# Clipping weight tiles at two places of a slot, and taking K's head sums from TensorE

**Profile.** One profiled execution on the slowest core, in us unless ns is written; L12 is line 12 of the kernel. 1 busy time (PEld: TensorE's weight loads), 2 busy tenths in 40 slices (PEclk: granted clock), 3 DMA queues, 4 the chain that ended last, 5 costly groups with the idle time before them and its releaser, 6 DMA issues.

```text
span 1981.8 us, 33501 instructions; the slowest of 8 cores (1963.1 to 1981.8 us)
## 1 busy us (share of the span) xinstructions
PE 1666.1 (84%) x11058; PEld 917.3 (46%) x11058; DVE 1396.8 (70%) x2250; ACT 1030.1 (52%) x1812; POOL 154.5 (8%) x201
## 2 busy tenths in 40 slices
PE   0469988986776777665699999999999999999997
PEld 0145655654444444442344454444445444444543
DVE  3357877877677676753587877778787777878774
ACT  2266777876565656651345444454544445454442
POOL 0001111111101011110000000000000000000000
PEclk9789999988888888877799999999999999999998
DMA  7357888885575565669201011010101101010100
GB/s 231 111 181 229 278 284 287 276 278 189 186 235 183 179 215 183 206 162 243 90 22 43 25 40 43 22 43 23 43 22 43 43 23 43 22 44 22 43 22 22
DMA packets 76345, 241.90 MB, mean 122 GB/s; under 512 B 8720, under 2 KB 26256, under 8 KB 71696
## 3 DMA queue, kind: packets, MB, share of 16 engines
q1 hardware_dynamic: 75456, 236.09, 36.5%
q0 software_dynamic: 720, 3.67, 1.4%
HBM read 200.93 MB, written 42.47 MB: 123 GB/s over the span
## 4 chain that ended last, share of the span: by engine, by line
PE 60%; DVE 15%; issue 7%; ACT 7%; DMA 6%; SPq 3%; POOL 1%; DVEq 1%; ACTq 0%; POOLq 0%
PE F L764 22%; PE F1a L746 11%; PE F1b L746 11%; PE KO L573 6%; DVE s_wmk L953 2%; DMA s_E<-lts 2%; DVE s_wqo L957 2%; PE TPb L728 2%; PE TPa L728 2%; SPq L462 2%; PE QBa L588 2%; ACT s_E L1250 2%; ACT s_wst L1212 1%; PE F1a L750 1%; PE F1b L750 1%
## 5 line engine op out<-in xcount | busy, mean ns | idle before, releaser
L764 PE MATMUL F<-s_w2r,s_qhfm 128*128 128x512 fp8e4 x2048 | 464.6, 380 | 0.5 <-ACT s_qhfm L1354 0.5
L764 PEld LDWEIGHTS F<-s_w2r,s_qhfm 128*128 128x128 bf16 x2048 | 195.5, 98 | 214.2 <-issue 3.5
L746 PE MATMUL F1a<-s_w1r,s_qxfm 128*128 128x512 fp8e4 x1024 | 245.5, 383 | 3.1 <-ACT s_qxfm L1354 3.1
L746 PE MATMUL F1b<-s_w1r,s_qxfm 128*128 128x512 fp8e4 x1024 | 241.9, 379 | 0.0
L1250 ACT ACTIVATE s_E<-s_E,s_ebias 128x128 f32<-128x128 f32 x512 | 156.0, 389 | 73.1 <-POOL s_E L502 73.0
L1364 ACT ACTIVATE s_gel<-F1a,s_c1col 128x1024 f16<-128x1024 f32 x64 | 71.0, 1110 | 198.2 <-PE F1a L750 198.2
L573 PE MATMUL KO<-s_wk,s_xnT 128*128 128x512 bf16 x512 | 150.5, 460 | 26.9 <-DVE s_xres L826 14.4
L746 PEld LDWEIGHTS F1a<-s_w1r,s_qxfm 128*128 128x128 bf16 x1024 | 100.8, 99 | 126.5 <-issue 8.1
L746 PEld LDWEIGHTS F1b<-s_w1r,s_qxfm 128*128 128x128 bf16 x1024 | 98.9, 98 | 113.5
L673 PE MATMUL KO<-s_wo,s_Yfm 128*128 128x512 bf16 x512 | 125.7, 402 | 26.3 <-DVE s_ksm L853 22.9
L961 DVE TENSOR_REDUCE s_sm<-s_gel 128x1 f32<-128x4096 f16 x32 | 141.4, 4420 | 3.8 <-DVE s_gel L1020 0.5
(11 more groups left out here) (172 smaller groups left out, 2755.9 us busy)
## 6 DMA issues: line engine op xcount, KB each, us to landing
s_E<-lts SPq DMA_DIRECT2D x32, 1024.0 KB, 7.9
s_wst<-w1T SPq DMA_DIRECT2D x64, 512.0 KB, 7.3
s_wst<-w2T SPq DMA_DIRECT2D x64, 512.0 KB, 6.4
s_xin<-x SPq DMA_DIRECT2D x32, 512.0 KB, 8.7
s_Pb<-pts SPq DMA_DIRECT2D x64, 256.0 KB, 7.9
s_xres<-x SPq DMA_DIRECT2D x32, 512.0 KB, 9.3
x2s<-s_xres SPq DMA_DIRECT2D x32, 512.0 KB, 8.4
s_xq<-x2s SPq DMA_DIRECT2D x32, 512.0 KB, 4.2
```

Of the source, the lines that this page charges most:

```text
L746: i = e.matmul(F1[n % 2][:, half * 512:(half + 1) * 512], qxfm[c % 2][:, kc * 128:(kc + 1) * 128], w1r[:, lo:lo + 512], start=(kc == 0), s ...
L764: i = e.matmul(F2[:, eh * 512:(eh + 1) * 512], qhfm[:, kc * 128:(kc + 1) * 128], w2r[:, kc * D + eh * 512:kc * D + (eh + 1) * 512], start= ...
```

**Old kernel.**

| what | before |
|---|---|
| time, median of 3 runs | 1978.34 us |
| time of the profiled execution | 1983.51 us |
| its span, slowest core (4) | 1981.8 us |
| spans of the 8 cores | 1963.1 to 1981.8 us |
| granted clock, mean of a core | 0.928 to 0.935 |
| TensorE busy, span / 550 to 700 us / 960 to 1980 us | 84% / 104.25 of 150 us / 1000.96 of 1020 us |
| VectorE busy, span / 550 to 700 us | 70% / 110.06 of 150 us |
| ScalarE busy, span / 550 to 700 us | 52% / 86.65 of 150 us |
| one rounding of a tile on ScalarE (L1212) | 1.22 to 1.24 us |
| one weight load of TensorE ahead of a K product (L573) | 114 ns |

**Reference program.**

```python
def attn(x):                       # linear attention with a decay per head and token
    q, k, v = proj(Wq), proj(Wk), proj(Wv)          # (b, H, t, 64)
    k = k / max(norm(k, axis=-1), 1e-12)
    k_bar = k.mean(axis=-1)                         # one number per head and token
    gamma = sigmoid(W_gamma * k_bar + b_gamma)
    lam = sigmoid(W_lambda * k_bar + b_lambda)
    rho = (1 - lam) * gamma
    # S = rho*S + (1-rho) * v k^T ;  y = q S, over the tokens
    return out @ Wo.T

def weight_quant(w):               # one scale for a whole matrix
    scale = 1 / clip(mean(abs(w)), 1e-5)
    return clip(round(w * scale), -1, 1) / scale

def ffn(x):                        # both layers with act_quant(x) (8 bits per row), weight_quant(w)
    h = gelu(bitlinear(layernorm(x), w1, b1))
    return bitlinear(layernorm(h), w2, b2)

x = x + layernorm(attn(layernorm(x)))
x = x + layernorm(ffn(layernorm(x)))
```

**Change tried.** Four things are changed, all in the attention stage.

- The four tiles of a slot of quantising are no longer rounded and clipped together at its end. ScalarE rounds up to three in mid-slot, ahead of its unloading of K, and one at the end; VectorE clips two in mid-slot, behind the scaling of the state, and two at the end. Nearly every tile is rounded half a slot or more ahead of its clip. The put of a tile and the load that reuses its buffer move with the clips.
- The clips work in place on the 32-bit tile, instead of through a 16-bit scratch tile; the buffers of loaded tiles go from five to six and those of stored tiles from four to three. The state is scaled in place too.
- The sums of K over each head are no longer reduced from KO by VectorE. The head sums of the columns of Wk are made once, held as two 16-bit parts (value and remainder), and eight products of 128x32 on TensorE give both parts for a chunk, into the first columns of a Q/V bank. VectorE copies and adds the two 16-column parts. KO is then released by ScalarE's copy, and not by the reduction.
- TensorE issues one Q/V projection ahead of the gate products, where it was behind them.

```diff
@@ -102,11 +102,10 @@
     xnT = [sb1("xnT%d" % i, [128, 8 * PT], BF16) for i in range(3)]
-    wst = [sb1("wst%d" % i, [128, 1024], F32) for i in range(5)]
+    wst = [sb1("wst%d" % i, [128, 1024], F32) for i in range(6)]
     xin = [sb1("xin0", [128, D], F32), sb1("xin1", [128, D], F32)]
     ksq = sb1("ksq", [128, D], F32)
-    wmk = sb1("wmk", [128, 1024], BF16)
-    wqo = [sb1("wqo%d" % i, [128, 1024], F8) for i in range(4)]
+    wqo = [sb1("wqo%d" % i, [128, 1024], F8) for i in range(3)]
     Ktok = [sb1("Ktok%d" % i, [128, PAIR * D], BF16) for i in range(3)]
@@ -124,8 +123,10 @@
     Sf = sb1("Sf", [128, 512], F32)
-    Sm = sb1("Sm", [128, 512], F32)
     Sbf = sb1("Sbf", [128, D], BF16)
+    wks = sb1("wks", [128, 8 * 2 * H], BF16)
+    wkf = sb1("wkf", [128, 8 * H], F32)
     absacc = sb1("absacc", [128, 64], F32)
...
@@ -295,7 +299,16 @@
     sum_at = {c: list(range(5 * (c - 1), min(64, 5 * c))) for c in range(1, 14)}
-    quant_at = {c: list(range(4 * (c - 14), 4 * (c - 13))) for c in range(14, 30)}
+    Q0, Q1 = 14, 29
+    round_mid, round_end, clip_mid, clip_end = {}, {}, {}, {}
+    for c in range(Q0, Q1 + 1):
+        n = 4 * (c - Q0)
+        round_mid[c] = list(range(max(0, n - 1), n + 2))
+        round_end[c] = [n + 2] if c < Q1 else [n + 2, n + 3]
+        clip_mid[c] = list(range(max(0, n - 2), n))
+        clip_end[c] = [n, n + 1] if c < Q1 else [n, n + 1, n + 2]
+    clip_mid[Q1 + 1] = [63]
     def summed_by_vector(n):
...
@@ -378,20 +395,20 @@
         def load_fw(k):
-            q.dma_start(wst[k % 5][:], fw_src(k % 64)).then_inc(fw_in[k % 5], 16)
+            q.dma_start(wst[k % 6][:], fw_src(k % 64)).then_inc(fw_in[k % 6], 16)
         def next_tile(n):
                 q.wait_ge(fw_abs_s, n - n // 4)
-            load_fw(n + 5)
+            load_fw(n + 6)
         def put_tile(n):
             q.wait_ge(fw_q, n + 1)
-            q.dma_start(fw_dst(n), wqo[n % 4][:]).then_inc(wqo_st[n % 4], 16)
-            if n + 5 < 64:
-                load_fw(64 + n + 5)
+            q.dma_start(fw_dst(n), wqo[n % 3][:]).then_inc(wqo_st[n % 3], 16)
+            if n + 6 < 64:
+                load_fw(64 + n + 6)
         load_x(0)
@@ -425,8 +442,6 @@
                 next_tile(n)
-            for n in quant_at.get(c - 1, []):
-                put_tile(n)
             if 1 <= c and c + 8 < NTT:
@@ -441,21 +456,25 @@
             if c == 0:
-                for k in range(5):
+                for k in range(6):
                     load_fw(k)
                             ).then_inc(x2_st[(c - 1) % 2], 16)
+            for n in clip_end.get(c - 1, []):
+                put_tile(n)
             if c + 2 < NTT:
                 spread_p(c + 2)
+            for n in clip_mid.get(c, []):
+                put_tile(n)
             if c == NTT - 2:
                 q.wait_ge(kred_done, NTT)
-                for i in range(4):
-                    q.wait_ge(wqo_st[i], 16 * 16)
+                for i in range(3):
+                    q.wait_ge(wqo_st[i], 16 * len(range(i, 64, 3)))
                 q.wait_ge(xn_ready, NTT)
@@ -560,7 +579,7 @@
             if c:
-                e.wait_ge(kred_done, min(c, 4))
+                e.wait_ge(k_out, min(c, 4))
             if c >= 5:
@@ -575,11 +594,29 @@
             i.then_inc(k_full, 1)
+        def k_sums(c):
+            if qn >= 2:
+                e.wait_ge(qv_out, qn - 1)
+            if c == 0:
+                e.wait_ge(wks_ready, 1)
+            elif c < 4:
+                e.wait_ge(ks_out, c)
+            src = xnT[(c // 2) % 3]
+            for kc in range(8):
+                lo = kc * PT + (c % 2) * 128
+                i = e.matmul(QB[qn % 2][:, 0:2 * H], src[:, lo:lo + 128],
+                             wks[:, kc * 2 * H:(kc + 1) * 2 * H], start=(kc == 0), stop=(kc == 7))
+            i.then_inc(ks_full, 1)
         def qv_proj(p, pc):
             e.wait_ge(t_free, xt_at(2 * p + 1))
+            if p and pc % 4 == 2:
+                e.wait_ge(ks_out, min(NTT, 2 * (p - 1) + pc // 4 + 5))
             if p == 0 and pc == 0:
+                e.wait_ge(ks_out, 4)
                 e.wait_ge(wcast_v, 12)
@@ -665,7 +702,7 @@
                 e.wait_ge(wcast_s, 20)
-            e.wait_ge(kred_done, min(NTT, c + 5))
+            e.wait_ge(k_out, min(NTT, c + 5))
             if c >= NTT - 4:
...
@@ -694,16 +735,18 @@
             scores(c, 0)
+            if p + 1 < NP:
+                qv_proj(p + 1, 4 * i)
+                qn += 1
             if i == 0 and p + 1 < NP:
             if p + 1 < NP:
-                qv_proj(p + 1, 4 * i)
-                qn += 1
                 qv_proj(p + 1, 4 * i + 1)
                 k_proj(c + 4)
+                k_sums(c + 4)
             if c + 6 < NTT:
@@ -845,12 +888,33 @@
             L.done(e.tensor_scalar(col, col, -1.0 / D, None, ALU.mult), cen_ready)
+        def head_sums():
+            e.wait_ge(wcast_v, 4)
+            e.wait_ge(wcast_s, 4)
+            L.settle()
+            for kh in range(2):
+                step(e.tensor_reduce(wkf[:, kh * 64:(kh + 1) * 64],
+                                     wk_sb[:, kh * 4 * D:(kh + 1) * 4 * D].rearrange("p (h j) -> p h j", j=DK),
+                                     AX.X, ALU.add))
+            parts = wks[:].rearrange("p (k two h) -> p k two h", k=8, two=2)
+            sums = wkf[:].rearrange("p (k h) -> p k h", k=8)
+            L.settle()
+            step(e.tensor_copy(parts[:, :, 0, :], sums))
+            L.settle()
+            L.done(e.tensor_tensor(parts[:, :, 1, :], sums, parts[:, :, 0, :], ALU.subtract), wks_ready)
+        def k_means(c):
+            bank = QB[k_sum_bank(c)]
+            lo = ((c // 2) % 2) * 32 + (c % 2) * 16
+            e.wait_ge(ks_full, c + 1)
+            step(e.tensor_copy(ksm[:, lo:lo + 16], bank[:, 0:H]))
+            L.settle()
+            L.done(e.tensor_tensor(ksm[:, lo:lo + 16], ksm[:, lo:lo + 16], bank[:, H:2 * H], ALU.add), ks_out)
         def k_reduce(c):
             lo = ((c // 2) % 2) * 32 + (c % 2) * 16
-            e.wait_ge(k_out, c + 1)
-            step(e.tensor_reduce(ssq[:, lo:lo + 16], ksq[:].rearrange("p (h j) -> p h j", j=DK),
-                                 AX.X, ALU.add))
-            L.done(e.tensor_reduce(ksm[:, lo:lo + 16], KO[:].rearrange("p (h j) -> p h j", j=DK),
+            e.wait_ge(ksq_done, c + 1)
+            L.done(e.tensor_reduce(ssq[:, lo:lo + 16], ksq[:].rearrange("p (h j) -> p h j", j=DK),
                                    AX.X, ALU.add), kred_done)
@@ -925,9 +989,10 @@
             e.wait_ge(p_in[c % 2], 32 * (c // 2 + 1))
+            e.wait_ge(sbf_done, c)
             L.settle()
             L.done(e.tensor_tensor(
-                Sm[:].rearrange("p (a j) -> p a j", j=DK), Sf[:].rearrange("p (a j) -> p a j", j=DK),
+                Sf[:].rearrange("p (a j) -> p a j", j=DK), Sf[:].rearrange("p (a j) -> p a j", j=DK),
                 row4(Pb[c % 2][:])[:, :, CH - 1:CH].broadcast_to([128, 8, DK]), ALU.mult), sm_done)
@@ -937,24 +1002,23 @@
             else:
-                e.wait_ge(sbf_done, c)
                 L.settle()
-                L.done(e.tensor_tensor(Sf[:], Sm[:], DS[:], ALU.add), sf_done)
+                L.done(e.tensor_tensor(Sf[:], Sf[:], DS[:], ALU.add), sf_done)
         def sum_tile(n):
-            e.wait_ge(fw_in[n % 5], 16 * (n // 5 + 1))
-            L.done(e.tensor_reduce(absacc[:, n:n + 1], wst[n % 5][:], AX.X, ALU.add,
+            e.wait_ge(fw_in[n % 6], 16 * (n // 6 + 1))
+            L.done(e.tensor_reduce(absacc[:, n:n + 1], wst[n % 6][:], AX.X, ALU.add,
                                    apply_absolute_value=True), fw_abs_v)
             L.settle()
-            step(e.tensor_scalar(wmk[:], wst[k % 5][:], -BIGM, 1.0, ALU.add, ALU.min))
-            if n >= 4:
-                e.wait_ge(wqo_st[n % 4], 16 * (n // 4))
-            L.settle()
-            L.done(e.tensor_scalar(wqo[n % 4][:], wmk[:], -1.0, None, ALU.max, saturate=False), fw_q)
+            step(e.tensor_scalar(wst[k % 6][:], wst[k % 6][:], -BIGM, 1.0, ALU.add, ALU.min))
+            if n >= 3:
+                e.wait_ge(wqo_st[n % 3], 16 * (n // 3))
+            L.settle()
+            L.done(e.tensor_scalar(wqo[n % 3][:], wst[k % 6][:], -1.0, None, ALU.max, saturate=False), fw_q)
         def scale_of(src, s0, out, iw):
@@ -1062,7 +1126,11 @@
                 cast_w(n)
+            if c == 2:
+                head_sums()
+        k_means(0)
         k_reduce(0)
+        k_means(1)
         k_reduce(1)
...
@@ -1109,9 +1179,13 @@
             if c < NTT:
                 scale_q(c)
                 shrink_state(c)
+            for n in clip_mid.get(c, []):
+                quant_tile(n)
             if c == 0:
                 for n in range(24, 32):
                     centre_w(n)
+            if c + 4 < NTT:
+                k_means(c + 4)
             if c + 6 < NTT:
                 unload_xT(c + 6)
             if c < NTT:
@@ -1126,11 +1200,9 @@
                 ln_in_b(c + 7)
```

(54 more changed lines are left out.)

**Effect.** The edit saved 2.8% of the run time.

| what | before | after |
|---|---|---|
| time, median | 1980.39 us (4 runs) | 1925.66 us (4 runs, 1922.48 to 1927.62) |
| ratio | 1 | 0.9720, 95% interval 0.9693 to 0.9747 |
| spans of the cores in the profiled execution | 1963.1 to 1981.8 us | 1910.9 to 1923.3 us |
| granted clock, mean of a core | 0.928 to 0.935 | 0.944 to 0.949 |

The account below looks back on a forecast made before the run. VectorE's order was taken to set the time of the sixteen quantising slots; shorter waits, filled idle time and cheaper K sums, less delays and slower clips, net 5 us a slot, 80 us in all: 1904 us, range 1884 to 1936.

Parts of the forecast that it names:

- The mid-slot term: Quantising slots: two tiles of 1.6 us moved into about 2 us of VectorE's mid-slot idle time, minus 2 us a slot.
- The term for the roundings: End of each quantising slot: VectorE's waits for ScalarE's roundings, 72 us over the stage, go; minus 4.5 us a slot.
- The tile terms: Quantising slots, per slot: minus 4.5 us rounding waits, minus 2 idle time, against 1 to 2 delays and 0.4 slower clips.
- Clips on 32-bit data: Quantising slots: VectorE's clips get slower because the scratch is now 32-bit, about 0.4 us a slot lost.
- The K sums: VectorE's 1.21 us reduction becomes two small operations, minus 0.7 us a quantising slot; summing slots lose zero to 10 us in all.
- Delays behind the early roundings: Quantising slots: three 1.2 us roundings before ScalarE's K unloading delay K's squares reduction and the output projection's operand 1 to 2 us.
- The way to the other side: Mid-slot roundings delay K and Y unloads by 3.7 us, transfers collide, small products cost 1 us a slot: 1995 us.

Follow-up runs that it names:

- tile part alone: Kernel before with roundings and clips at two places, in place, six load and three store buffers, K sums still reduced by VectorE: 1941.66 us, ratio 0.9775.
- K sums alone: Kernel before with head sums as small TensorE products, one Q/V projection ahead of the gates, state scaled in place: 1973.06 us, ratio 0.9927.

**Why the prediction was right, and which terms were off.**

It said 1904 us, within 1884 to 1936, and faster with a chance of 0.93; measured was 1925.66 us, ratio 0.972.

The range allowed a gain of 44 to 96 us, and the 55 us measured are 25 us short of the 80 that the sum gave.

**Main cause.** The gain is the order of the tile work in the sixteen slots that quantise the feed-forward weights. They took 448.1 us and take 390.3, and the rest of the kernel is the same within a few microseconds. The tile part alone gives a ratio of 0.9775 (0.9754 to 0.9797), four fifths of the gain. It works in two ways of about the same size: with roundings early and all clips still at the slot's end, the quantising slots fell by 29.6 us, and moving two clips of each slot into mid-slot, with a third rounding, took off another 32.5 us with the same four store buffers. In VectorE's records the first is the wait for ScalarE's roundings, 67.7 us before and 7.3 after, and the second the 22.0 us wait for transposes, which is gone.

**The waits for roundings and the mid-slot idle time.** The forecast took 4.5 and 2 us a slot off for these, 104 us in all. Against them it set 1 to 2 us a slot for what the early roundings push back and 0.4 us for slower clips, some 30 us, added 11 us for the K sums, and rounded 85 down to 80. The mechanism was right. The mid-slot term, 32 us, met 32.5 measured, in part by luck: the wait for transposes fell by only some 21 us, and another 9 came from a wait the forecast hadn't, for ScalarE's copy of K (18.7 us with all clips at the end, 9.4 with two in mid-slot). The term for the roundings was too large by what it set free elsewhere: with the clips at the end, 62 us of that wait went, and 27 came back in two others. The tile terms together came to some 74 us. The tile part alone gave 47.5 us (448.1 to 400.7), and 62.1 with a fourth store buffer, still 12 short.

**The term that was missing: store buffers.** The change also cuts the buffers of clipped tiles from four to three and issues the puts of the end clips later, behind the store of the residual. The forecast had no term for it. A store took 8.8 us in the slot followed here, and the median landing of these stores went from 4.8 and 3.6 us to 7.2 and 6.8 (the first and the second weight matrix). The stage's DMA share rose from 0.60 to 0.73 and the puts moved behind the 512 KB store of the residual; with the puts ahead of it and a share of 0.67, the medians were 4.8 and 4.6 us. Which of the two makes them late is not parted. VectorE waits 20.4 us for them. With four buffers in the tile part alone the quantising slots take 386.0 us and not 400.7, and the ratio is 0.9716 and not 0.9775, 12 us. If a fourth buffer does as much in the whole change, where it was not run, that is two thirds of the 22 us between the forecast's 80 and the 57.8 gained there.

**Clips on 32-bit data.** The forecast counted 0.4 us a slot for them. Each pass took 694 ns before and 694 ns after, so the term was zero. The trace of the kernel before had the first pass, from the 32-bit tile to 16 bits, at the same 694 ns as the second, from 16 bits, and that was reason to expect it.

**The K sums.** The forecast counted 0.7 us a slot, 11 us in the quantising slots, and zero to 10 us lost in the summing slots. With the K sums alone the quantising slots fell from 448.1 to 437.1 us, 11.0 us, and the kernel by 0.7% (0.9903 to 0.9951). In the whole change the slots that sum the weights lost 2.7 us on the slowest core and 0.1 us in the mean of the eight. Both terms held. The K sums have a price of their own that the forecast didn't name: VectorE's wait for ScalarE's reciprocal norm of K went from 3.7 to 14.1 us with the K sums alone, and to 2.2 us with the tile part alone. That VectorE merely comes there sooner is likely, and was not tested.

**Delays behind the early roundings.** The forecast had 1 to 2 us a slot, 16 to 32 us in all, for ScalarE's later unloading of K and of the output projection's operand. VectorE's wait for ScalarE's copy of K went from 5.2 to 9.7 us in the tile part alone, 0.3 us a slot. With two roundings in mid-slot and not three, the odd slots, which also compute the gates, fell from 27.4 to 26.6 us, while the even ones grew by 1.4 us as the wait for stores went from 20.4 to 28.0 us; the ratio stayed (0.9731 against 0.9720). So the third rounding costs up to 0.8 us in an odd slot, 4.5 us over the eight odd slots, and the term was smaller than forecast as far as it was measured.

**A second term that was missing: the clip ahead of the gates.** Before, the first clip of a slot stood between VectorE's gate sums and its use of ScalarE's logarithm of them, and VectorE waited for nothing there. The change puts all end clips behind it. VectorE then waits 13.1 us, a mean of 1.9 us in seven odd slots, about as long as the clip that used to stand there (1.6 us). It waits 13.5 us in the tile part alone, with three store buffers or four, and not at all with the K sums alone, so the wait comes with the tile order; and it stands in the chain of the odd slot that was followed. Whether a clip put back in that place gives the 13 us back was not run. It is the nearest candidate for the 7 us of the shortfall that the stores leave.

**A wait that looked costly and wasn't.** After the change TensorE waits 38.4 us in the quantising slots for VectorE's copy of the K sums, which stands behind the mid-slot clips, 3 us in a slot. The forecast had not seen it. Moving the copy ahead of the clips gained nothing that could be measured: the ratio is 0.9721 (0.9675 to 0.9767), TensorE waits elsewhere, and VectorE waits 16.1 us for the products. In the slot followed, VectorE's own program came to the next norm only 0.34 us sooner than TensorE. The forecast followed VectorE alone; that was right for the kernel before, but in the changed kernel the odd slot's chain runs over ScalarE as well.

**The way to the other side** (the mid-slot roundings delay everything, the transfers collide, 1995 us) is half seen, in stores that land later, and was far from enough to undo the gain: the measured time is 69 us below it.

**What to carry to other kernels.**

Where one engine's program order sets a slot, look for two things in its records: work at the slot's end that waits for a helper, and idle time in mid-slot that the same work could fill; here each was worth about 30 us over sixteen slots. When work is moved, follow its buffers as well as its inputs: a store that was hidden behind four buffers stood on the path with three. Look also at what the moved work used to cover. A clip of 1.6 us taken from between a request to a helper and its answer left 1.9 us of waiting there. Where slots alternate, compare even with even and odd with odd, for one edit can shorten the one and lengthen the other, and the sum shows nothing. And a large new wait in the list is a question and not yet a cost: TensorE's 38.4 us could be moved away without a gain.

**What the runs showed of the hardware.**

**The granted clock rises as TensorE's waits go.** Before the change TensorE waited 73.7 us in the quantising slots for VectorE's decayed scores, right ahead of the K products, up to 7.3 us at a time, and after it 26.7 us. The granted clock, a mean over stretches at its two levels of 1.2 and 2.4 GHz, was 0.84 of the upper one before and 0.92 after. The K products took 509 ns each before and 430 after, 15 us less for the same 224. In slot 21 before, TensorE had waited 6.7 us when its scores began at 639.5 us; its granted clock was 0.50 from 639 to 643 us, the lower level, 0.51 to 645 and 1.00 from there, and the sixteen K products took 5.7 us. In slot 21 after it hadn't waited, the clock was 1.00 throughout, and they took 3.6 us:

```profile
L573 PE MATMUL KO<-s_wk,s_xnT 128*128 128x512 bf16 x224 | 75.1, 509 | 9.0 <-DVE s_xres L826 9.0
```

```profile
L592 PE MATMUL KO<-s_wk,s_xnT 128*128 128x512 bf16 x224 | 60.2, 430 | 5.7 <-DVE s_xres L869 5.3
```

**Two clip passes of different input width cost the same.** The second pass, 128x1024 to 8 bits, took 694 ns from a 16-bit tile and 694 ns from a 32-bit tile. The Trainium skill, "VectorE: DVE Perf Modes", section "The perf-mode tier table", puts `tensor_scalar` on 16-bit data in SBUF at four times the base rate and on 32-bit data at twice. Here the two were alike; the table has no entry for an 8-bit output, and the measurement decides.

**Small instructions of VectorE stretch beside GpSimd's mask.** An addition of 128x64 took 2.02 us before, in a slot where the mask was running, and 225 ns on average after:

```profile
653.99 2.00 POOL L502 TENSOR_SCALAR_AFFINE_SELECT s_E<-s_E 128x2048 f32<-128x2048 f32 x1
654.04 2.02 DVE L873 TENSOR_TENSOR s_zg<-s_zg,s_b2g 128x64 f32<-128x64 f32 x1
```

After the change it is the instruction on `kbar` that meets the mask (1.63 us, and 1220 ns on average, where it was 193). It has merely moved. An instruction with one input can meet it too: a 128x64 scaling that took 195 ns before took 1116 on average in the tile part alone, and in one slot 1.81 us, from 634.58 us on, beside a mask from 634.33 to 636.34. The Trainium skill, "SBUF — State Buffer", section "SBUF: two separate sides", says that VectorE and GpSimd hold a shared pair of ports as an exclusive lock for a whole instruction, and that a VectorE operation with two SBUF inputs takes part in it against a GpSimd operation that reads SBUF. The trace agrees: the mask reads SBUF and starts 0.05 us ahead of the addition, which ends 0.07 us behind it.

**The small products are cheap.** Eight products of 128x32 with their weight loads ran from 610.19 to 610.76 us in one slot, 0.6 us; the forecast had 0.9, from eight weight loads of 114 ns.
